# Operands of VectorE's sums moved from SBUF to PSUM in a graph kernel's hops and last norm

### Which function is being tuned?

```python
src2, dst2 = concatenate([src, dst]), concatenate([dst, src])
e2 = concatenate([e, e])
e2 = e2 / segment_sum(e2, dst2)[dst2]          # weights, 4 heads
e3 = where(src3 == dst3, 0, e2 with self loops of weight 0)
def f(y):
    return segment_sum(y[src3] * e3, dst3)     # 50,000 nodes x 128 features
k1 = f(x); k2 = f(x + k1/3); k3 = f(x + (k2 - k1/3)); k4 = f(x + (k1 - k2 + k3))
y = x + 0.125 * (k1 + 3 * (k2 + k3) + k4)
out = layernorm(x + y)
```

### What does the change do?

The hops' weights (wt) and reciprocal sums (inv) of all batches but the last move from SBUF to PSUM, the last batch's stay in SBUF as wt_end and inv_end. The reciprocals are taken in place in e_sum and copied to PSUM. In hops 1 to 3, ScalarE writes share x us of each batch to a PSUM buffer (shared), and VectorE adds it to tp one batch later, after it has formed the next batch's z; the last batch is done in one instruction as before. In the last norm, ScalarE writes the doubled features to PSUM, up to two chunks ahead, and VectorE adds them to the gathered totals.

```diff
...
 UR = ZROW + 8
 B = 8
 NB = C // B
+CP = C - B
 SN = 512
 SHIFT = 15
...
         def sem(name):
             return ctx.enter_context(nc.semaphore(name))
-        bank = [ctx.enter_context(nc.psum_tensor(f"bank{i}", [128, 512], F32)) for i in range(8)]
+        psum = ctx.enter_context(nc.psum_tensor("psum", [128, 4096], F32))
+        bank = [psum[:, i * 512:(i + 1) * 512] for i in range(8)]
         ident = sb("ident", [128, 128])
...
         chain = sb("chain", [128, 128])
         far_i = sb("far_i", [128, C], I32)
         far_row = sb("far_row", [128, C], I32)
-        wt = sb("wt", [128, C, H])
-        inv = sb("inv", [128, C, H])
+        wt = psum[:, 0:CP * H].rearrange("p (c h) -> p c h", h=H)
+        inv = psum[:, CP * H:2 * CP * H].rearrange("p (c h) -> p c h", h=H)
+        wt_end = sb("wt_end", [128, B, H])
+        inv_end = sb("inv_end", [128, B, H])
+        shared = psum[:, 2 * CP * H:2 * CP * H + B * D]
+        carry = bank[7][:, 0:D]
         inv_first = sb("inv_first", [128, H])
         cross_sum = sb("cross_sum", [128, D])
         fin_idx = sb("fin_idx", [128, NCH * R], I32)
...
                                       stop=(r % 4 == 3 or r == RR - 1))
                     t.then_inc(node_mm, 1)
                 pe.wait_ge(wt_set, 10)
-                pe.matmul(bank[0][:, 0:H], chain[:, :], e_last[:, :], start=True, stop=True).then_inc(last_done, 1)
+                pe.matmul(bank[7][:, 0:H], chain[:, :], e_last[:, :], start=True, stop=True).then_inc(last_done, 1)
             @block.vector
             def _(v):
...
                 v.tensor_tensor(differ[:, :], far[:, :], keyf[:, :], ALU.not_equal).then_inc(wt_set, 1)
                 v.tensor_scalar(far_i[:, :], far[:, :], 0.0, None, ALU.max).then_inc(wt_set, 1)
                 v.wait_ge(wt_set, 11)
-                v.tensor_tensor(wt[:, :, :], edge_s[:, :, 1:1 + H], differ[:, :].unsqueeze(2).to_broadcast([128, C, H]),
-                                ALU.mult).then_inc(wt_set, 1)
+                v.wait_ge(n_res, NCH + 1)
+                v.tensor_tensor(wt, edge_s[:, 0:CP, 1:1 + H],
+                                differ[:, 0:CP].unsqueeze(2).to_broadcast([128, CP, H]), ALU.mult)
+                v.tensor_tensor(wt_end[:, :, :], edge_s[:, CP:C, 1:1 + H],
+                                differ[:, CP:C].unsqueeze(2).to_broadcast([128, B, H]), ALU.mult).then_inc(wt_set, 1)
                 v.wait_ge(last_done, 1)
-                v.tensor_copy(e_carry[:, :], bank[0][:, 0:H]).then_inc(wt_set, 1)
+                v.tensor_copy(e_carry[:, :], bank[7][:, 0:H]).then_inc(wt_set, 1)
                 v.wait_ge(wt_set, 13)
                 for h in range(H):
...
                                            ALU.mult, ALU.add).then_inc(wt_set, 1)
                 v.wait_ge(wt_set, 17)
-                v.scalar_tensor_tensor(inv[:, :, :].rearrange("p c h -> p h c"), e_sum[:, :, :], 0.0, e_sum[:, :, :],
+                v.scalar_tensor_tensor(e_sum[:, :, :], e_sum[:, :, :], 0.0, e_sum[:, :, :],
                                        ALU.is_equal, ALU.add).then_inc(wt_set, 1)
                 v.wait_ge(wt_set, 18)
-                v.reciprocal(inv[:, :, :], inv[:, :, :]).then_inc(wt_set, 1)
+                v.reciprocal(e_sum[:, :, :], e_sum[:, :, :]).then_inc(wt_set, 1)
                 v.wait_ge(wt_set, 19)
+                v.tensor_copy(inv.rearrange("p c h -> p h c"), e_sum[:, :, 0:CP])
+                v.tensor_copy(inv_end[:, :, :].rearrange("p c h -> p h c"), e_sum[:, :, CP:C])
                 for h in range(H):
-                    v.tensor_tensor_reduce(junk[:, h, 0:C], inv[:, :, h], is_end[:, :], 1.0, 0.0, ALU.mult, ALU.add,
+                    v.tensor_tensor_reduce(junk[:, h, 0:C], e_sum[:, h, :], is_end[:, :], 1.0, 0.0, ALU.mult, ALU.add,
                                            inv_first[:, h:h + 1]).then_inc(wt_set, 1)
                 v.wait_ge(wt_set, 23)
...
         t_in = [sem(f"h_t_in{i}") for i in range(3)]
         u_out = [sem(f"h_u_out{i}") for i in range(3)]
         t_out = [sem(f"h_t_out{i}") for i in range(3)]
-        (z_set, run_set, us_set, tn_set, row_kept, first_in, carried, x_set, x_out) = (sem("h_" + n) for n in (
-            "z_set", "run_set", "us_set", "tn_set", "row_kept", "first_in", "carried", "x_set", "x_out"))
+        (shared_set, z_set, run_set, us_set, tn_set, row_kept, first_in, carried, x_set, x_out) = (sem("h_" + n) for n in (
+            "shared_set", "z_set", "run_set", "us_set", "tn_set", "row_kept", "first_in", "carried", "x_set", "x_out"))
         def hop(h):
...
             def by_head(t):
                 return t[:, :, :].rearrange("p j (h f) -> p (j h) f", h=H)
-            def per_head(w, cs):
-                return w[:, cs, :].rearrange("p j h -> p (j h)").unsqueeze(2).to_broadcast([128, B * H, HF])
+            def per_head(w):
+                return w[:, :, :].rearrange("p j h -> p (j h)").unsqueeze(2).to_broadcast([128, B * H, HF])
             def gxv(i):
                 return gx[i][:, 0:B * width].rearrange("p (j f) -> p j f", j=B)
...
                 @block.tensor
                 def _(pe):
                     pe.wait_ge(run_set, run0 + C - 1)
-                    pe.matmul(bank[0][:, 0:D], chain[:, :], zt[(NB - 1) % 2][:, B - 1, :], start=True, stop=True
+                    if h:
+                        pe.wait_ge(tn_set, t0 + NB - 1)
+                    pe.matmul(carry, chain[:, :], zt[(NB - 1) % 2][:, B - 1, :], start=True, stop=True
                               ).then_inc(carried, 1)
                 @block.scalar
                 def _(act):
-                    if h == 0:
+                    if h:
+                        for b in range(NB - 1):
+                            act.wait_ge(us_set, done + b + 1)
+                            if b:
+                                act.wait_ge(tn_set, t0 + b)
+                            act.mul(shared, us[b % 3][:, :, :].rearrange("p j f -> p (j f)"), share
+                                    ).then_inc(shared_set, 1)
+                    else:
                         for b in range(NB):
                             act.wait_ge(g_in[b % 4], (slot(b, 4, h) + 1) * B * 16)
                             act.copy(far_row[:, b * B:(b + 1) * B], gxv(b % 4)[:, :, D].bitcast(I32)
...
                 @block.vector
                 def _(v):
+                    def add_total(b):
+                        v.wait_ge(t_in[b % 3], slot(b, 3, h - 1) * 16 + 16)
+                        if b >= 3:
+                            v.wait_ge(t_out[b % 3], slot(b, 3, h - 1) * 16)
+                        if b < NB - 1:
+                            v.wait_ge(shared_set, (h - 1) * (NB - 1) + b + 1)
+                            v.tensor_tensor(tn[b % 3][:, :, :].rearrange("p j f -> p (j f)"), shared,
+                                            tp[b % 3][:, :, :].rearrange("p j f -> p (j f)"), ALU.add
+                                            ).then_inc(tn_set, 1)
+                        else:
+                            v.wait_ge(us_set, done + b + 1)
+                            v.scalar_tensor_tensor(tn[b % 3][:, :, :], us[b % 3][:, :, :], share, tp[b % 3][:, :, :],
+                                                   ALU.mult, ALU.add).then_inc(tn_set, 1)
                     for b in range(NB):
-                        cs = slice(b * B, (b + 1) * B)
                         z = zt[b % 2]
+                        w, r = (wt_end, inv_end) if b == NB - 1 else (wt[:, b * B:(b + 1) * B, :],
+                                                                      inv[:, b * B:(b + 1) * B, :])
                         v.wait_ge(g_in[b % 4], (slot(b, 4, h) + 1) * B * 16)
                         if h == 0:
...
                                 f = slice(i * HF, (i + 1) * HF)
                                 t = v.scalar_tensor_tensor(z[:, :, f], gxv(b % 4)[:, :, f], 1.0,
-                                                           wt[:, cs, i].unsqueeze(2).to_broadcast([128, B, HF]),
+                                                           w[:, :, i].unsqueeze(2).to_broadcast([128, B, HF]),
                                                            ALU.mult, ALU.mult)
                             t.then_inc(z_set, 1)
                         else:
-                            v.scalar_tensor_tensor(by_head(z), by_head(gxv(b % 4)), 1.0, per_head(wt, cs),
+                            v.scalar_tensor_tensor(by_head(z), by_head(gxv(b % 4)), 1.0, per_head(w),
                                                    ALU.mult, ALU.mult).then_inc(z_set, 1)
+                            if b >= 1:
+                                add_total(b - 1)
                         v.wait_ge(z_set, done + b + 1)
                         for j in range(B):
                             c = b * B + j
...
                         v.wait_ge(run_set, run0 + b * B + B - 1)
                         if h < 3 and b >= 3:
```

(34 more changed lines are left out.)

### What did one profiled run look like?

One profiled execution on the slowest core, in us unless ns is written; L12 is line 12 of the kernel. 1 busy time (PEld: TensorE's weight loads), 2 busy tenths in 40 slices (PEclk: granted clock), 3 DMA queues, 4 the chain that ended last, 5 costly groups with the idle time before them and its releaser, 6 DMA issues. The chain is left out here.

```text
span 5056.6 us, 25791 instructions
## 1 busy us (share of the span) xinstructions
PE 992.3 (20%) x5636; PEld 815.2 (16%) x5636; DVE 2427.8 (48%) x7329; ACT 607.8 (12%) x1752; POOL 3158.7 (62%) x2952
## 2 busy tenths in 40 slices
PE   0355666656401116810000000000000000000000
PEld 0124555656400104610000000000000000000000
DVE  6993444443300007964554555545554546433233
ACT  0001111111100006820000000000000000003243
POOL 0006777777677770046776777767776777746766
PEclk9997777777755558955555555555555555555555
DMA  8002333333301115723333555545554434334454
GB/s 228 11 5 63 59 61 62 60 63 60 70 13 22 25 29 197 268 95 91 100 99 100 184 184 183 189 156 186 183 184 164 139 122 159 128 108 139 136 154 122
DMA packets 294505, 581.90 MB, mean 115 GB/s; under 512 B 118824, under 2 KB 147294, under 8 KB 294349
## 3 DMA queue, kind: packets, MB, share of 16 engines
q1 hardware_dynamic: 172669, 383.36, 21.9%
q0 software_dynamic: 116128, 169.55, 15.1%
q10 hardware_dynamic: 5552, 27.34, 1.6%
HBM read 332.26 MB, written 247.75 MB: 115 GB/s over the span
## 5 line engine op out<-in xcount | busy, mean ns | idle before, releaser
L1004 POOL DMA_INDIRECT gx<-u,far_row x1176 | 1266.7, 1077 | 403.1 <-issue 356.6
L1004 POOL DMA_INDIRECT gx<-x,far_i x392 | 401.1, 1023 | 438.9 <-POOLq L781 307.6
L1056 DVE SCALAR_TENSOR_TENSOR zt<-zt,cont 128x128 f32<-128x128 f32 x1564 | 551.6, 353 | 227.6 <-DVE zt L1056 73.8
L1128 POOL DMA_INDIRECT o_ag<-total,fin_idx x390 | 381.3, 978 | 175.2 <-issue 115.2
L800 POOL DMA_INDIRECT edge_s<-edge_d,edge_id x392 | 391.2, 998 | 140.7 <-issue 131.9
L552 POOL DMA_INDIRECT xs<-in_x_dram,node_idx x196 | 195.3, 996 | 435.4 <-POOLq L175 375.9
L1021 PE MATMUL bank<-zt,chain 128*128 128x128 f32 x8 | 3.2, 501 | 2289.3 <-DVE zt L1056 2289.3
L1046 DVE SCALAR_TENSOR_TENSOR zt<-gx,wt 128x1024 f32<-128x1024 f32 x147 | 180.3, 1227 | 565.7 <-DMA gx<-u,far_row 565.7
L544 POOL DMA_INDIRECT agg<-summed,sc_idx x196 | 320.2, 1634 | 154.6 <-issue 123.2
L1021 PEld LDWEIGHTS bank<-zt,chain 128*128 128x128 f32 x8 | 2.0, 310 | 2290.2 <-DVE zt L1056 2290.2
L734 ACT ACTIVATE o_log_v<-o_mv,eps_t 128x6 f32<-128x6 f32 x66 | 19.7, 299 | 2100.6 <-issue 1800.0
(11 more groups left out here) (182 smaller groups left out, 3383.1 us busy)
## 6 DMA issues: line engine op xcount, KB each, us to landing
u<-us SPq DMA_DIRECT2D x147, 512.0 KB
total<-tn SPq DMA_DIRECT2D x147, 512.0 KB
tp<-total SPq DMA_DIRECT2D x98, 512.0 KB
agg<-zero ACTq DMA_DIRECT2D x49, 544.5 KB
ag<-agg SPq DMA_DIRECT2D x65, 396.0 KB
x<-normed SPq DMA_DIRECT2D x65, 387.0 KB
o_xc<-x SPq DMA_DIRECT2D x65, 387.0 KB
tp<-u SPq DMA_DIRECT2D x49, 512.0 KB
```

The lines of the kernel that those rows point to most:

```text
L1004: g.indirect_dma_start(gx[b % 4][:, j * width:(j + 1) * width], None, source[:, :], bass.IndirectOffsetOnAxis(ap=idx[:, c:c + 1], axis=0)) ...
L1056: v.scalar_tensor_tensor(z[:, j, :], prev, cont[:, c:c + 1], z[:, j, :], ALU.mult, ALU.add).then_inc(run_set, 1)
L1128: g.indirect_dma_start(ag[s % 4][0:P, r, 0:D], None, total[2][:, :], bass.IndirectOffsetOnAxis(ap=at, axis=0)).then_inc(o_row[s % 4], 16)
```

### What were the times without the change?

| | |
|---|---|
| median of 3 runs | 5077.19 us (5067.49 to 5080.5) |
| profiled execution, own time | 5058.77 us |
| its span in the trace | 5056.6 us |
| GpSimd (POOL) busy | 3158.7 us, 62% of the span |
| VectorE (DVE) busy | 2427.8 us, 48% |
| ScalarE (ACT) busy | 607.8 us, 12% |
| hop 0, its first gather's start | at 2203.4 us |
| hops 1 to 3, first to last gather's start | 2758.2 to 4440.5 us |
| last norm's gathers | 390, mean 978 ns |
| TensorE clock granted in the hops | 0.50 |
| traffic, 2900 to 3100 us | 188 GB/s, DMA share 0.56 |

### What was predicted before the run?

GpSimd's queue of 392 gathers a hop was taken as the bound: 135 us off hops 1 to 3, 27 off hop 0, about 13 off the last norm, 175 us, against some 10 us of copies, late shares and slower reads; 4910 us, 4870 to 4985.

### What happened to the run time?

The kernel now needs 0.78% more time.

The changed kernel takes 5110.9 us (median of 10 runs, 5099.5 to 5120.7), the kernel before 5070.8 us (median of 10, 5058.2 to 5080.5): ratio 1.0078, 95% interval 1.0065 to 1.0090. It is slower by 0.8%, where 175 us less was forecast. The profiled execution of the changed kernel took 5134.9 us, with a span of 5133.1 us.

A forecast was written before the change was run, and what follows sets the result against it.

The forecast's parts named there:

- 175 us of shorter gathers: GpSimd's gathers: hops 1 to 3 lose 135 us, hop 0 27 us, the last norm about 13 us.
- who held the gathers up, and by how much: Hops: VectorE's large sums with two SBUF inputs hold a gather up, 1.82 us against 0.94 undisturbed; one SBUF input doesn't.
- that this time lies on the path: Hops and last norm: all 175 us lie on GpSimd's path, its other waits in hops 1 to 3 being short.
- the first of the sum: Hops: an undisturbed gather takes 0.94 us after a 0.30 us gap, 1.24 us; the excess above 0.94 comes from VectorE.
- The strongest other side: Hops: sums with one PSUM input hold gathers up as before, only added copies and waits remain, about 5090 us; slower: 0.02.
- its lesser doubt: GpSimd's gathers: a faster queue could run into its transfers' landing and give back a third; no chance of its own given.
- VectorE would stay under the 10 us of eight gathers: Hops: VectorE's three large and eight running sums take 6.7 us a batch, below the 10 us of eight gathers.

### Why was the prediction wrong?

Forecast was 4910 us, by 175 us of shorter gathers; measured were 5110.9 us against 5070.8.

- **Right: who held the gathers up, and by how much.** The forecast read from single gathers that VectorE's large sums with two SBUF inputs delay them, and that a PSUM operand ends that. The mean gather fell from 1077 to 952 ns in hops 1 to 3, from 1023 to 950 ns in hop 0 and from 978 to 946 ns in the last norm, and GpSimd's busy time by 190 us. With only the weights and reciprocal sums in PSUM, that is with two of the three large sums of a batch changed, it was 991 ns in hops 1 to 3. In the kernel before, the 420 gathers of these hops that began under a large sum took 1310 ns on the mean, the 551 that ran beside none 946. The Trainium skill's page "SBUF — State Buffer", section "Who interferes with whom", puts this on the second SBUF input; the means agree.
- **Wrong: that this time lies on the path.** The step that failed is the first of the sum: that an undisturbed gather costs 0.94 + 0.30 = 1.24 us, so that all above it is lost time and comes off the hops. That holds for one gather and for the first hundred or so of a hop, not for the whole hop. The kernel before ran its hops at 1.36 to 1.41 us a gather; the changed kernel, with gathers 73 to 125 ns shorter on the mean, at 1.38 to 1.40; and in six more variants of the two no hop came below 1.33. This is the main cause of the outcome: over a hop a gather costs about 1.40 us with VectorE's delay or without it, and the gathers of the four hops took 2174 us after the change and 2169 before it. That the pace is the gathers' own, the changed kernel shows with half of VectorE's running sums left out. VectorE then waited for nothing but gathered rows in hops 1 to 3, and yet the gathers of hop 1 slowed from 1.25 us apart for the first 174 to 1.40 us for the last 197. Its four hops took 13 us less than those of the kernel before with the same omission (2174.8 against 2188.1 us), a small part of the 175 us forecast.
- **Why slower and not the same: the ends of the hops.** When gathers run ahead of 1.40 us, VectorE falls into stretches where its instructions take 1.40 us each on the mean: batches of 15.4 us instead of 6.64. In hop 1 of the changed kernel the first such stretch begins after 53 gathers. Three of that hop's stretches end when 153, 241 and 305 gathers have been issued, at 1.39 to 1.40 us a gather since the hop began, which looks as if the lead on that pace were used up. At the last gather VectorE still has three to five batches to finish, and the hop's end, from there to the next gather that needs its stores, takes 20 to 35 us; in the profiled executions the four ends grew from 70.9 to 117.9 us. That GpSimd's lead does it was tried: held to two batches instead of four, the changed kernel had ends of 59.6 us, gathers about as long (2185 us), and took 5070.7 us against 5090.4 of the kernel before on that chip. The kernel before was not run with two batches.
- **The strongest other side, as forecast, was the wrong one.** It said that sums with one PSUM input might hold gathers up as before. They don't. Nearer was its lesser doubt, that a faster queue would run into its transfers' landing and give back a third: the queue did run into a limit, which took all of it, but not by the size of the transfers, since with gathers of 64 rows instead of 128 the pace stayed at 1.39 us. That VectorE would stay under the 10 us of eight gathers, by 6.7 us of work a batch, was right for its work and wrong for its pace, with batches of 15.4 us.
- **The doubt could have been read ahead.** In the edge stage of the kernel before, gathers of rows of only 32 bytes come 1.25 us apart at first and 1.40 us apart in the later half, also where VectorE is idle (timeline: start us, us):

```profile
1881.37 1.10 POOL L800 DMA_INDIRECT edge_s<-edge_d,edge_id  x1 [0.30 <-issue]
1882.77 1.10 POOL L800 DMA_INDIRECT edge_s<-edge_d,edge_id  x1 [0.30 <-issue]
1884.17 1.10 POOL L800 DMA_INDIRECT edge_s<-edge_d,edge_id  x1 [0.30 <-issue]
```

- The last norm of the kernel before said the same: 390 gathers at a mean of 978 ns, yet from 4491.6 to 5035.9 us, 1.40 us apart. There the change won nothing either: in the profiled executions it took 565.0 us before and 568.7 after.

```profile
L1128 POOL DMA_INDIRECT o_ag<-total,fin_idx x390: 938/944/1802, 4491.6 to 5035.9; - x195
```

What stays open is what sets the 1.40 us. Runs rule out the number of rows (64 instead of 128: 1.39 us a gather), the hand-over to ScalarE (without it 5108.2 us, with the same slow batches), and for VectorE's slow batches the second SBUF input (four memsets that read nothing make them longer by 4 x 1.40 us). That a gather and a VectorE instruction have the same 1.40 us suggests one limit for both; this wasn't shown. The Trainium skill's page "NOTIFIC — Programmer's Manual", section 1.2, says that a queue of event records can be set to stall its producer until there is space; whether such records, those of the profile among them, have a part in it, no run here shows.

### What carries over to other kernels?

Divide the length of a whole stage by its count of instructions before calling the shortest pitch its limit: if stages with different disturbances all come to the same mean, taking a disturbance away may win nothing, as here. A producer that may run further ahead didn't help here, where its mean pace stayed the same, and the lead came back as a backlog at the end of the stage; with the lead cut from four batches to two, the changed kernel went from 0.8% slower to 0.4% faster than the kernel before.

### What did the runs show of the hardware?

- Indirect gathers, one column of 64 or 128 rows each, ran 1.20 to 1.25 us apart for the first 50 to 174 of a stage where no large sum with two SBUF inputs held them up, and 1.33 to 1.41 us apart over a whole hop, with rows of 512 or 516 bytes; in the edge stage, with rows of 32 bytes, the later ones were 1.40 us apart.
- While gathers were ahead of that pace, VectorE completed one instruction per 1.40 us on the mean, its running sums mostly 0.70 or 1.40 us apart: 11, 13, 15 and 17 instructions took 15.4, 18.2, 21.0 and 23.8 us, with memsets of one element counting like sums of 1024.
- A gather that began under a VectorE sum of 128x1024 with two SBUF inputs ended 0.82 us after the sum (median of 420), so it took up to 2.0 us instead of 0.94.
